# The variance chains of a fused feed-forward and attention pipeline, moved from GpSimd to VectorE

**Trace summary.** The page is one execution under the profiler, slowest core; times in us unless marked ns, Lnnn a source line. Parts: engine busy times, 40 slices in busy tenths (PEclk is TensorE's granted clock), DMA queues, the critical chain, the costliest instruction groups (busy, mean ns, idle before and its releaser), DMA issues. The chain is left out here.

```text
span 1999.9 us, 35220 instructions
## 1 busy us (share of the span) xinstructions
PE 1600.9 (80%) x12162; PEld 1109.9 (55%) x12167; DVE 1250.4 (63%) x2566; ACT 1020.3 (51%) x2035; POOL 694.9 (35%) x1144
## 2 busy tenths in 40 slices
PE   6999947999999999987998917667676766767664
PEld 5668826555555555546677814445565545655553
DVE  6635668887878887827546647775565654654433
ACT  2434423888888888853334413244454543544541
POOL 0787623111111111110887634313333343333331
PEclk9999968999999999996999957787888888988886
DMA  6123321111111111105123320000000000000000
GB/s 233 38 77 95 115 69 27 27 38 27 38 28 38 28 38 27 27 8 191 53 78 98 108 95 0 1 2 1 1 4 4 5 4 7 4 4 7 4 6 8
DMA packets 50494, 83.08 MB, mean 42 GB/s; under 512 B 11124, under 2 KB 35124, under 8 KB 49652
## 3 DMA queue, kind: packets, MB, share of 16 engines
q1 hardware_dynamic: 41236, 62.07, 10.8%
q0 software_dynamic: 9088, 18.76, 2.8%
HBM read 43.18 MB, written 31.22 MB: 37 GB/s over the span
## 5 line engine op out<-in xcount | busy, mean ns | idle before, releaser
L1883 DVE TENSOR_REDUCE z_parts<-z_pM 128x4 f32<-128x512 f32 x576 | 373.1, 685 | 95.1 <-PE z_pM L1621 91.1
L1798 ACT ACTIVATE z_Pr<-z_pE 128x512 f32<-128x512 f32 x576 | 322.5, 597 | 84.6 <-PE z_pE L1645 81.8
L1645 PE MATMUL z_pE<-z_QM,z_QK 128*128 128x512 f32 x576 | 250.5, 437 | 7.8 <-DMA z_QM<-z_Q 5.2
L1990 POOL TENSOR_SCALAR_AFFINE_SELECT z_Pr<-z_Pr 128x512 f32<-128x512 f32 x128 | 81.6, 637 | 480.3 <-ACT z_Pr L1798 480.3
L1621 PE MATMUL z_pM<-z_KM,z_Q 128*128 128x512 f32 x576 | 233.5, 410 | 1.5 <-DVE z_Q L1873 0.9
L1645 PEld LDWEIGHTS z_pE<-z_QM,z_QK 128*128 128x128 f32 x576 | 107.6, 187 | 158.6 <-ACT z_Pr L1798 91.4
L356 POOL DMA_INDIRECT slot_results<-m_yq,m_xq x156 | 153.4, 984 | 74.7 <-ACT m_yq L561 43.5
L1020 PE MATMUL f_p<-k_ident,f_pm 128*128 128x128 f32 x256 | 48.2, 320 | 146.2 <-POOL f_pm L1407 136.8
L332 POOL DMA_INDIRECT slot_rows<-m_XN,m_dest x128 | 131.0, 1024 | 94.3 <-DVE m_dest L650 58.9
L1658 PE MATMUL z_pO<-z_Pr,z_V 128*9 128x512 f32 (+3 forms) x1536 | 159.3, 488 | 0.1
L960 PE MATMUL f_gup<-s_wguT,f_xT 128*128 128x352 f32 x256 | 115.9, 538 | 23.9 <-DVE f_src L1240 12.8
(11 more groups left out here) (274 smaller groups left out, 3952.7 us busy)
## 6 DMA issues: line engine op xcount, KB each, us to landing
slot_rows<-in_c_pad SPq DMA_DIRECT2D x2, 5070.0 KB, 24.7
m_xq<-slot_rows SPq DMA_DIRECT2D x38, 260.0 KB, 4.1
z_QM<-z_Q SPq DMA_DIRECT2D x128, 64.0 KB, 2.0
z_KM<-z_QK SPq DMA_DIRECT2D x60, 128.0 KB, 2.4
m_raw<-in_gu SPq DMA_DIRECT2D x2, 2048.0 KB, 8.9
m_XN<-slot_results SPq DMA_DIRECT2D x8, 512.0 KB, 4.4
m_raw<-slot_results SPq DMA_DIRECT2D x8, 512.0 KB, 5.6
slot_results<-m_yq,m_xq POOLq DMA_INDIRECT x156, 2.2
```

The costliest lines, as they stand in the source:

```text
L1645: mm(pE[e % 2][:, :].rearrange("p (h c) -> p h c", h=4), QK[G % RING][:, kt * P:(kt + 1) * P], QM[half][:, :, q * P:(q + 1) * P], start=Tr ...
L1798: a.activation(Pr[j % 4][:, :, q * P:(q + 1) * P], pE[e % 2][:, :].rearrange("p (h c) -> p h c", h=4), ACT.Exp, scale=DH0 ** -0.5).then_in ...
L1883: v.tensor_reduce(parts[:, qt, kb, :], pM[n % 3][:, :].rearrange("p (h k) -> p h k", h=4), AX.X, ALU.max).then_inc(maxed, 1)
L1990: g_.affine_select(blk, blk, [[0, 4], [1, P]], ALU.is_ge, 0.0, base=0, channel_multiplier=-1).then_inc(selected, 1)
```

**Timings so far.**

| | before |
|---|---|
| median of 3 runs | 1998.78 us |
| lowest and highest | 1994.12 and 1999.51 us |
| the profiled execution's own time | 2001.88 us |
| its span in the trace | 1999.9 us |
| busy in the span: TensorE (PE) | 1600.9 us, 80% |
| VectorE (DVE) | 1250.4 us, 63% |
| ScalarE (ACT) | 1020.3 us, 51% |
| GpSimd (POOL) | 694.9 us, 35% |
| chain of waits that ended last: PE, DVE, POOL, issue | 18%, 8%, 6%, 6% of the span |

**Reference program.**

```python
def _layernorm(x, axis=-1, eps=1e-05):
    m = jnp.mean(x, axis=axis, keepdims=True)
    v = jnp.var(x, axis=axis, keepdims=True)
    return (x - m) / jnp.sqrt(v + eps)
...
x = x + 0.5 * _L1_ffn_ref(_layernorm(x, axis=-1), L1_ffn_w_gate, L1_ffn_w_up, L1_ffn_w_down)
x = x + _L1_attn_ref(_layernorm(x, axis=-1), L1_attn_in_proj_weight, L1_attn_in_proj_bias, L1_attn_out_proj_weight, L1_attn_out_proj_bias)
x = x + 0.5 * _L1_ffn_ref(_layernorm(x, axis=-1), L1_ffn_w_gate, L1_ffn_w_up, L1_ffn_w_down)
```

**Patch.** VectorE issues the Newton steps itself, straight behind its aggregation, and GpSimd issues none. Two semaphores that carried the hand-over and GpSimd's step count go. The arithmetic and its order are the same.

```diff
+                def inverse_root(k):
+
+                    T, t0, t1, centred = CHAINS[k]
+                    t, means = slice(t0, t1), mv[:, :].rearrange("p (t c) -> p t c", c=2)
+                    st.count(v.tensor_scalar(var[:, t], var[:, t], -0.5, None, ALU.mult))
+                    st.done(v.tensor_scalar(root[:, t], root[:, t], ROOT_SCALE, None, ALU.mult))
+                    for turn in range(3):
+                        st.done(v.tensor_tensor(sq[:, t], root[:, t], root[:, t], ALU.mult))
+                        st.done(v.tensor_tensor(sq[:, t], sq[:, t], var[:, t], ALU.mult))
+                        st.done(v.tensor_scalar(sq[:, t], sq[:, t], 1.5, None, ALU.add))
+                        op = v.tensor_tensor((rstd if turn == 2 else root)[:, t], sq[:, t], root[:, t], ALU.mult)
+                        if turn < 2 or centred:
+                            st.done(op)
+                    if centred:
+                        st.done(v.tensor_tensor(sq[:, t], means[:, t, 0], rstd[:, t], ALU.mult))
+                        op = v.tensor_scalar(shift[:, t], sq[:, t], -1.0, None, ALU.mult)
+                    op.then_inc(scaled, 1)
+
                 def aggregate(k):
...
-                    v.tensor_scalar(root[:, t].bitcast(U), var[:, t].bitcast(U), 1, 0x7FFFFFFF, ALU.logical_shift_right, ALU.bitwise_xor).then_inc(aggregated, 1)
+                    st.done(v.tensor_scalar(root[:, t].bitcast(U), var[:, t].bitcast(U), 1, 0x7FFFFFFF, ALU.logical_shift_right, ALU.bitwise_xor))
+                    inverse_root(k)
...
             @block.gpsimd
             def _(pool):
                 g_ = nc.gpsimd
-                st = Steps(pool, nroot)
-
-                def inverse_root(k):
...
-                    pool.wait_ge(aggregated, k + 1)
...
                 for T in TICKS:
...
-                    for k, chain in enumerate(CHAINS):
-                        if chain[0] == T:
-                            inverse_root(k)
```

More of the change, by code:

```diff
@@ L885, in tail_stage @@
             s.sem(x) for x in ("small_loaded", "high_done", "wl_ready", "spread", "bias_made", "bo_ready", "biased"))
-        nstep, nroot, aggregated, scaled, xn_ready, xq_ready, hq_ready, qstep, neg_ready = (
-            s.sem(x) for x in ("nstep", "nroot", "aggregated", "scaled", "xn_ready", "xq_ready", "hq_ready", "qstep", "neg_ready"))
+        nstep, scaled, xn_ready, xq_ready, hq_ready, qstep, neg_ready = (
+            s.sem(x) for x in ("nstep", "scaled", "xn_ready", "xq_ready", "hq_ready", "qstep", "neg_ready"))
         x_turned, xT_kept, gated, silu_ready, h_ready, h_turned, hT_kept, down_ready, x_updated = (
@@ L1350, in _ @@
                 g_ = nc.gpsimd
-                st = Steps(pool, nroot)
-                def inverse_root(k):
-                    T, t0, t1, centred = CHAINS[k]
-                    t, means = slice(t0, t1), mv[:, :].rearrange("p (t c) -> p t c", c=2)
-                    pool.wait_ge(aggregated, k + 1)
[L1358 to L1370, removed]
                 def negate(n):
```

**Outcome.** The edit saved 3.4% of the run time.

The changed kernel takes 1929.54 us (median of 8 runs, 1926.3 to 1932.47) against 1996.64 us for the kernel before (8 runs): a ratio of 0.9663, 95% interval 0.9651 to 0.9675, or 67.1 us. The profiled executions have spans of 1999.9 and 1929.4 us, 70.5 us apart.

What follows compares the result with a forecast made beforehand. Around variance chains, the hand-over to GpSimd was taken as the bound, its mask product waiting behind the chain. Terms of 42, 25 and 13 us sum to 80 us, from 1998.8 to about 1919 us, range 1885 to 1955.

Steps and rivals of the forecast that it cites:

- a chain costs VectorE about 3 us: New root steps on VectorE, ahead of quantising and key copy: about 3.2 us per centred chain, 2.8 us for the other.
- Eleven ticks with one centred chain: Ticks with a single centred variance chain: second gate-up product some 3.8 us earlier in each, 42 us in all.
- Five ticks with two chains: Ticks holding two variance chains: each perhaps 5 us shorter, 25 us in all.
- Three early row chains and the start: Three early ticks with a row chain alone, plus the kernel's start: some 13 us gained.
- The way to a slower end: Chain ticks: VectorE truly limits; about 70 us of steps added, half given back by GpSimd; 2030 us; slower has chance 0.05.

**Why the prediction was right.**

**The main cause.** GpSimd works through its instructions in order, and the mask product that TensorE needs for its next transposes stood behind a chain that it does not depend on. TensorE waited 128.1 us for that product, and the change brought this to 0.3 us. With the chains left on GpSimd but put behind the product, the kernel took 1896.19 us; with the chains on VectorE and a useless copy left in GpSimd's old place, it took 2001.14 us, against 1995.85 us for the kernel before in the same series. So the gain follows the position in GpSimd's order and not the engine that makes the result. The Trainium skill says the same of the queues (PSUM — Partial Sum Buffer, Engine vs sequencer instructions): those of ScalarE, VectorE and GpSimd are strict FIFO. These two runs agree with it.

**The time.** 1929.54 us measured, 1919 forecast, 1885 to 1955 given as the range: 67 us gained where 80 were summed.

**Each term.** That a chain costs VectorE about 3 us was right: from the start of the first guess of the root to the start of the last step, 16 steps on, it is 3.03 us (1753.59 to 1756.62 us).

- Eleven ticks with one centred chain, 3.8 us each, 42 us: the sum is close, partly by luck. Seven of them gave 3.6 to 5.5 us, 29.7 together, and the last three 17.6 us, 47 us in all; the eleventh, at the end, gave a few tenths. But the 3.8 was a wait of 9.33 us from a tick that has no quantising step, less 5.5 us of VectorE's work that includes such a step, of 1.15 us, from a tick with two chains. Within one and the same tick, the second gate-up product starts 5.0 to 6.0 us earlier (six of the seven, by the timelines; in the tick of the 9.33 us from 9.14 to 4.09 us behind the first guess). What follows it, up to VectorE's next masking step (one in each tick), became 0.6 to 1.7 us longer, because TensorE's granted clock there was 0.50 to 0.73, where it had been 0.81 to 1.00. The prediction had put this at nothing. The two errors largely cancelled: in the tick of the 9.33 us, 5.05 less 1.42 is 3.63 us.
- Five ticks with two chains, "perhaps 5 us" each, 25 us: too high; they gave 3.1 to 3.6 us, 16.5 together. This term was guessed, although the rows held part of what it needed. In the first of these ticks the second gate-up product starts 12.75 us behind the first guess before and 8.89 us after, 3.86 us earlier; in the other four it starts 5.2 to 6.4 us earlier. There the guess was right about the wait, and 2.1 to 2.8 us of it were lost again behind it. In the second of the five, that stretch from the product to the next masking step, before and then after (length; busy us of PE, PEld, DVE, ACT, POOL; granted clock, DMA share, GB/s):

```profile
1524.99:1529.61 4.62, 2.81 (x62) 1.85 (x64) 2.48 (x8) 1.57 (x4) 1.28 (x1) 1.00 0.08 28
```

```profile
1501.84:1509.29 7.45, 5.04 (x53) 3.25 (x57) 3.91 (x8) 1.99 (x5) 3.23 (x3) 0.50 0.05 18
```

The stretch became 2.83 us longer. Of these, 2.23 are TensorE's own busy time, at the 1.2 GHz level instead of the 2.4 GHz level, and 0.60 the row centring that it waits for (1.71 us instead of 1.11). Before, the down projection (2.54 us) ran between the wait and this product; in the changed kernel it has already run ahead of the wait, in 1.50 us, and the product comes directly behind 7.83 us of idling.

- Three early row chains and the start, 13 us, given without a working: the term that failed. It gave 1.6 us. Two of the row chains lie ahead of the first mask product, and what waits for the root in all three is VectorE's own centring, which had idled 7.6 us for it in the three together. In the third, while GpSimd worked, VectorE had two quantising steps and the key copy to do, was idle only 3.06 us before the centring, and its own chain now takes 2.7 us. The timeline before, then after:

```profile
1346.26 0.17 DVE L1194 TENSOR_SCALAR f_root<-f_var 128x4 uint32<-128x4 uint32 x1
...
1352.28 2.93 DVE L1294 TENSOR_SCALAR f_xn<-k_X,f_mv,f_rstd 128x128 f32<-128x128 f32 x4 [3.06 <-POOL f_rstd L1364]
```

```profile
1341.23 0.17 DVE L1212 TENSOR_SCALAR f_root<-f_var 128x4 uint32<-128x4 uint32 x1
...
1346.77 2.51 DVE L1313 TENSOR_SCALAR f_xn<-k_X,f_mv,f_rstd 128x128 f32<-128x128 f32 x4
```

From the first guess to the centring it is 6.02 us before and 5.54 after: the same work, done by one engine in place of two that overlapped.

**The way to a slower end**, VectorE being the true limit all along, did not come about, but half of it is true. VectorE waited 113.9 us for the down projection before, and 1.5 us after: it had the room. Now it is the limit in these ticks; TensorE waits 61.1 us for its gate product, and with 8 steps of each chain left out the kernel takes 1879.88 us, 49.7 us less. The price of this way was low too: 26 chains at 2.8 and 3.2 us are 80 us of new steps, where it said 70; VectorE's busy time grew by 63 us.

**What to carry to other kernels.**

When a wait names a product, look at what stands ahead of it in the same engine's order: if the product does not depend on that, putting it first can be worth more than moving the work (1896.19 us here against 1929.54). A chain of dependent small steps that moves to another engine earns its gain only where it ran beside nothing needed; where its new engine was busy meanwhile and idle for 3 us, 3 us of steps gain nothing. Sum such a change tick by tick, take the time before and the time after from the same tick, and ask what directly follows the wait: here TensorE's work behind it ran at a lower granted clock than before, and gave part of the gain back.

**What was not expected of the hardware.**

A wait can cost TensorE more than its length. In one tick with one centred chain, the gate-up pair took 1.51 us after 2.86 us of idling, and the clock granted from there to the end of the tick was 0.56; with two Newton steps left out it took 0.83 us after 1.70 us of idling, at 1.00. This was 1.52 of the 2.68 us that the eight steps fewer saved in that tick. The length of the wait does not decide it alone. With the two Newton steps left out, two other ticks idle equally long behind the same down projection, and the pair then runs differently (timeline):

```profile
1438.52 0.83 PE L960 MATMUL f_gup<-s_wguT,f_xT 128*128 128x352 f32 x2 [2.79 <-DVE f_src L1259]
...
1511.98 1.26 PE L960 MATMUL f_gup<-s_wguT,f_xT 128*128 128x352 f32 x2 [2.79 <-DVE f_src L1259]
```

From there to the end of the tick the granted clock is 1.00 in the first and 0.54 in the second. What makes the difference stays open.

GpSimd's steps were not all alike in the kernel before. In the tick with two chains (timeline, from 1422 us on):

```profile
1423.31 1.15 DVE L1229 SCALAR_TENSOR_TENSOR f_y<-f_m,f_y 128x960 f32<-128x960 f32 x1
1423.33 1.19 POOL L1362 TENSOR_TENSOR f_sq<-f_sq,f_var 128x4 f32<-128x4 f32 x1
...
1427.45 0.20 POOL L1362 TENSOR_TENSOR f_sq<-f_sq,f_var 128x4 f32<-128x4 f32 x1
```

The same step took 1.19 us beside a VectorE instruction of 1.15 us with two inputs in SBUF, and 0.20 us with VectorE idle. The Trainium skill (GPSIMD Engine Reference, Specifications) says that GpSimd shares its SBUF interfaces with VectorE, with contention when a VectorE instruction has two SBUF inputs; this row agrees, but no run here took the collision alone away.
